# Two eighths of a ternary rounding moved from the attention into the fold ahead of it, and a mixture's tokens and weights turned alternately

## The diff under test

The fold loads the first two eighths of the ternary weights and rounds them beside the value copies of pairs 2 to 5; the statistics of `x`, which stood behind the copies of pairs 5 and 6, are spread over the same four pairs. The run rounds eighth b + 2 beside batch b, so batches 6 and 7 have none beside them. The norm's little chain in the fold stands ahead of the last value copy. The eighths' raw weights use the place of the head weights, which are loaded later, and the rotation's operands lie where the values go afterwards. The turning gets a function of its own, in which weights and tokens alternate, the tokens have four banks, and VectorE alternates between normalizing and taking the low part.

```diff
@@ Norm.vector
-    def vector(self, dve):
+    def vector(self, dve, between=None):
...
         nc.vector.tensor_scalar(t1[:], t0[:], EPS_LN, None, ALU.add).then_inc(self.var_ready, 1)
+        if between:
+            between()
         dve.wait_ge(self.std_ready, 1)
         link(nc.vector.reciprocal(rstd[:], t0[:]))
@@ Attention0.fold
+    EARLY = 2
...
                     for n in range(RAW, NPAIR):
                         sp.wait_ge(f_ready, n - RAW + 1)
                         load(n)
+                        if n == RAW:
+                            ternary.load(sp, 0, self.EARLY)
...
                     setup.rotate(dve)
-                    for n in range(NPAIR):
+                    beside = (lambda: ternary.find_scale(dve, 0), lambda: ternary.round(dve, 0),
+                              lambda: ternary.find_scale(dve, 1), lambda: ternary.round(dve, 1))
+                    for n in range(NPAIR - 1):
                         values_copy(n)
-                        if n in (5, 6):
+                        if 2 <= n < 6:
+                            beside[n - 2]()
                             dve.wait_ge(c.x_loaded, 16)
-                            for t in range(NT // 2 * (n - 5), NT // 2 * (n - 4)):
+                            for t in range(NT // 4 * (n - 2), NT // 4 * (n - 1)):
                                 ins = nc.vector.bn_stats(c.stats[:, t, :], c.X[:, t, :])
                     ins.then_inc(x_stats, 1)
                     dve.wait_ge(x_stats, 1)
-                    norm.vector(dve)
+                    norm.vector(dve, between=lambda: values_copy(NPAIR - 1))
+
+                @block.gpsimd
+                def _(pool):
+                    for i in range(self.EARLY):
+                        ternary.scale(pool, i)
@@ Attention0.run
-                    ternary.load(sp)
+                    ternary.load(sp, self.EARLY, NB)
+                    sp.wait_ge(ternary.cast, NB)
+                    for t, n in ((c.head_w, "a2_w"), (c.head_par, "head_parity")):
+                        sp.dma_start(t[:], c.d[n]).then_inc(c.head_loaded, 16)
...
-                        ternary.find_scale(dve, b)
+                        if b + self.EARLY < NB:
+                            ternary.find_scale(dve, b + self.EARLY)
                         tail(b)
                         if b + 3 < NB:
                             normalize(b + 3)
-                        ternary.round(dve, b)
+                        if b + self.EARLY < NB:
+                            ternary.round(dve, b + self.EARLY)
...
-                        ternary.scale(pool, b)
+                        if b + self.EARLY < NB:
+                            ternary.scale(pool, b + self.EARLY)
@@ turn_high_low, called by ternary_ffn in the place of transpose_x
+    nc, RX = c.nc, 4
...
+        PX = ctx.enter_context(nc.psum_tensor("f0_px", [P, RX, 512], F32))
+        PW = ctx.enter_context(nc.psum_tensor("f0_pw", [P, 2, 1024], BF16))
+        in_turns = lambda weights, tokens: [weights(0), weights(1), tokens(0), tokens(1)] + [
+            part(i) for i in range(2, 6) for part in (weights, tokens)] + [tokens(6), tokens(7)]
...
+                nc.vector.tensor_copy(idb[:], c.ident[:]).then_inc(set_up, 1)
+                norm.vector(dve)
+                for b in range(3):
+                    normalize(b)
+                for b in range(NB):
+                    if b + 3 < NB:
+                        normalize(b + 3)
+                    low_part(b)
...
+                pe.wait_ge(set_up, 1)
+                in_turns(weights, tokens)
...
+                norm.scalar(act)
+                in_turns(weights, tokens)
```

More of the change, by code:

```diff
@@ L124, in __init__, with fold @@
         self.STG, self.PO = ps("staging", [P, 512]), ps("out", [P, 512])
-    def fold(self, d):
+    EARLY = 2
+    def fold(self, d, ternary):
         nc, c, RAW = self.nc, self.c, self.RAW
@@ L137, in fold @@
             PZ, PY, PF = self.STG[:], self.PO[:], self.TR[:].rearrange("p a n -> p (a n)")
-            setup, norm, x_stats = Setup(c, ctx), Norm(c, "n0"), c.sem("x_stats")
+            setup, norm, x_stats = Setup(c, self.VP), Norm(c, "n0"), c.sem("x_stats")
             with nc.Block() as block:
@@ L306, in run @@
             mx, sm, rc = (sb(n, [P, 2, H]) for n in ("mx", "sm", "rc"))
-            ternary.allocate(ctx)
             normed, x_filled, x_copied, scored = sem("normed"), sem("x_filled"), sem("x_copied"), sem("scored")
@@ L1235, in run, with transpose_x @@
         release_retired(self.c)
-def transpose_x(c, name, XT, rows=None, logits=None, low=None, loads=None,
-                before=None, first_loads=None, keep=None):
-    before_dve, before_pe, before_act = before or (lambda eng: None,) * 3
+def transpose_x(c, name, XT, rows=None, logits=None, loads=None, first_loads=None, keep=None):
     norm = Norm(c, f"{name}_norm")
-    split = c.sem(f"{name}_x_split")
     nc = c.nc
@@ L1260, in _ @@
             def _(dve):
-                before_dve(dve)
                 norm.vector(dve)
@@ L1266, in _ @@
                                             ALU.subtract, ALU.mult).then_inc(normed, 1)
[L1267 to L1274, removed]
                 if keep is not None:
@@ L1313, in turn_logits @@
                     ins.then_inc(turned, 1)
-                before_pe(pe)
                 for b in range(NB):
@@ L1319, in _ @@
                     if b >= 2:
-                        pe.wait_ge(copied if low is None else split, b - 1)
+                        pe.wait_ge(copied, b - 1)
                     for k in range(KC):
@@ L1333, in _ @@
                 norm.scalar(act)
-                before_act(act)
                 with act.Fori(0, NB // 2) as i:
@@ L1533, in allocate, with load @@
         N = self.N
-        self.raw, self.m = sb("raw", [P, 2, N, 64], F32), sb("below", [P, N, 64], BF16)
+        self.raw, self.m = self.c.head_w[:].rearrange("p (a g n) -> p a g n", a=2, n=64), sb("below", [P, N, 64], BF16)
         self.r, self.s = sb("rounded", [P, 2, N, 64], BF16), sb("scale", [P, 2, N], BF16)
         self.g, self.gn = sb("sum", [P, N], F32), sb("threshold", [P, N], F32)
-    def load(self, sp):
+    def load(self, sp, first, last):
         n = self.N * 64
-        for i in range(NB):
+        for i in range(first, last):
             if i >= 2:
@@ L1585, in scale, with turn_high_low, _, normalize @@
         g.tensor_tensor(w, w, r, ALU.add).then_inc(self.scaled, 1)
+def turn_high_low(c, ternary, XH, XL, WGU, WP):
+    nc, RX = c.nc, 4
+    norm = Norm(c, "f0_norm")
+    set_up, w_filled, w_copied = c.sem("f0_ident_ready"), c.sem("f0_w_filled"), c.sem("f0_w_copied")
+    normed, x_filled, x_copied, x_split = (c.sem(f"f0_{n}") for n in ("normed", "x_filled", "x_copied", "x_split"))
+    with ExitStack() as ctx:
+        xn = ctx.enter_context(nc.sbuf_tensor("f0_xn", [P, NT, D], F32))
+        idb = ctx.enter_context(nc.sbuf_tensor("f0_ident", [P, P], BF16))
+        PX = ctx.enter_context(nc.psum_tensor("f0_px", [P, RX, 512], F32))
+        PW = ctx.enter_context(nc.psum_tensor("f0_pw", [P, 2, 1024], BF16))
+        in_turns = lambda weights, tokens: [weights(0), weights(1), tokens(0), tokens(1)] + [
+            part(i) for i in range(2, 6) for part in (weights, tokens)] + [tokens(6), tokens(7)]
+        with nc.Block() as block:
+            @block.vector
+            def _(dve):
+                def normalize(b):
+                    for t in range(2 * b, 2 * b + 2):
+                        nc.vector.tensor_scalar(xn[:, t, :], c.X[:, t, :], c.mean[:, t:t + 1], c.rstd[:, t:t + 1],
+                                                ALU.subtract, ALU.mult).then_inc(normed, 1)
+                def low_part(b):
+                    dve.wait_ge(x_copied, b + 1)
+                    cols = slice(b * SQ, (b + 1) * SQ)
+                    nc.vector.tensor_tensor(XL[:, :, cols], PX[:, b % RX, :].rearrange("p (k s) -> p k s", k=KC),
+                                            XH[:, :, cols].bitcast(F32), ALU.subtract).then_inc(x_split, 1)
+                nc.vector.tensor_copy(idb[:], c.ident[:]).then_inc(set_up, 1)
[6 more added lines that the diff above has]
+                    low_part(b)
+            @block.tensor
+            def _(pe):
+                wf = ternary.w[:].rearrange("p g n -> p (g n)")
+                def weights(f):
+                    if f >= 2:
+                        pe.wait_ge(w_copied, f - 1)
+                    for i in range(8):
+                        if f < 4:
+                            at = (4 * f + i % 4) * D + (i // 4) * P
+                        else:
+                            at = 16 * D + (i % 2) * F0 + (4 * (f - 4) + i // 2) * P
+                        ins = nc.tensor.transpose(PW[:, f % 2, i * P:(i + 1) * P], wf[:, at:at + P], idb[:])
+                    ins.then_inc(w_filled, 1)
+                def tokens(b):
+                    pe.wait_ge(normed, 2 * b + 2)
+                    if b >= RX:
```

(43 more changed lines are left out.)

## What the kernel has to compute

```python
x = x + L0_xattn(layernorm(x), ctx_512)          # the fold and the run of Attention0
x = x + L0_ffn(layernorm(x), w_gate_up, w_proj)  # ternary_ffn

def ternary_quant(w_fp32, g=64):
    w = w_fp32.astype(bfloat16)
    w_g = w.reshape(-1, g)
    scale = clip(mean(abs(w_g), axis=-1, keepdims=True), 1e-08, None)
    q = clip(round(w_g / scale), -1, 1)
    w_hat = (q * scale).reshape(w.shape)
    return w + stop_gradient(w_hat - w)

def L0_ffn(x, w_gate_up, w_proj):
    gate, up = split(einsum('bsd,hd->bsh', x, ternary_quant(w_gate_up)), 2, axis=-1)
    h = rms_norm(silu(gate) * up)
    return einsum('bsh,dh->bsd', h, ternary_quant(w_proj))
```

## The kernel as it stood

| | |
|---|---|
| median of 3 runs | 1769.11 us (1769.04 to 1770.54) |
| profiled execution | 1769.62 us, span 1767.8 us |
| TensorE busy over the span | 1599.0 us (90%) |
| VectorE, ScalarE, GpSimd busy | 953.8 us (54%), 560.0 us (32%), 678.4 us (38%) |
| granted TensorE clock, mean of the core | 0.957 |
| granted clock in 72 to 80 us (end of the fold, begin of the run) | 0.81 |
| granted clock in 214 to 224, 224 to 230, 230 to 245, 245 to 250 us | 0.65, 0.50, 0.61, 0.73 |
| TensorE busy in 214 to 224 us | 0.49 us of 10 |

### Its profile

How to read it: one execution, slowest core, us unless ns; L and a number is a source line. 1 busy time by engine, 2 the same in 40 slices (tenths; PEclk the granted TensorE clock), 3 DMA queues, 4 the chain that set the end, 5 groups by cost and what they waited for, 6 DMA issues and landing times. The chain is left out here.

```text
span 1767.8 us, 27369 instructions
## 1 busy us (share of the span) xinstructions
PE 1599.0 (90%) x9922; PEld 1187.0 (67%) x9923; DVE 953.8 (54%) x1687; ACT 560.0 (32%) x1152; POOL 678.4 (38%) x503
## 2 busy tenths in 40 slices
PE   8899878889999999978997979999997946999998
PEld 4466667757788888746764744555555726999998
DVE  2599868845665666473338963233247955222222
ACT  3332244431111111142333645322214532333332
POOL 0045523403444444325751321333331404566654
PEclk9999979989999999998999989999998987999999
DMA  7200000050000000041340020000004045221221
GB/s 209 65 18 28 9 1 0 0 191 2 1 1 1 1 1 1 1 188 57 104 138 30 1 93 19 0 1 1 0 1 191 1 159 178 35 36 33 36 34 12
DMA packets 36875, 82.98 MB, mean 47 GB/s; under 512 B 7312, under 2 KB 24208, under 8 KB 34096
## 3 DMA queue, kind: packets, MB, share of 16 engines
q1 hardware_dynamic: 24304, 62.17, 9.9%
q0 software_dynamic: 12480, 19.57, 5.0%
HBM read 66.10 MB, written 16.53 MB: 47 GB/s over the span
## 5 line engine op out<-in xcount | busy, mean ns | idle before, releaser
L703 PE MATMUL a_staging<-a_xT,a_M 128*128 128x256 f32 x768 | 172.8, 386 | 8.2 <-DVE a_V L847 7.5
L896 POOL TENSOR_TENSOR a_rotated<-a_U,a_V 128x512 f32<-128x512 f32 x96 | 122.4, 1276 | 119.1 <-DVE a_V L847 119.1
L703 PEld LDWEIGHTS a_staging<-a_xT,a_M 128*128 128x128 f32 x768 | 143.4, 193 | 36.3 <-DVE a_V L847 10.3
L2809 PEld LDWEIGHTS f_up<-f_rows_t,f_w_static 128*128 128x128 f32 x1248 | 147.7, 195 | 3.5 <-ACT f_rows_t L2843 1.5
L2809 PE MATMUL f_up<-f_rows_t,f_w_static 128*128 128x128 f32 x1248 | 148.0, 278 | 1.2 <-DVE f_w_static L2874 1.2
L2852 ACT ACTIVATE f_hidden<-f_up,f_w_static 128x128 f32<-128x128 f32 x312 | 88.9, 368 | 179.5 <-PE f_up L2809 179.5
L2820 PE MATMUL f_down<-f_w,f_hidden 128*128 x624 | 141.0, 379 | 0.0
L2776 POOL DMA_INDIRECT out_x<-f_rows_out,f_result_at x39 | 91.9, 2355 | 96.9 <-DVE f_rows_out L2888 96.9
L2820 PEld LDWEIGHTS f_down<-f_w,f_hidden 128*128 128x128 f32 x624 | 115.6, 190 | 14.1
L2888 DVE SCALAR_TENSOR_TENSOR f_rows_out<-f_down,f_list_weights,f_bias_weighted 128x256 f32<-128x256 f32 x39 | 18.9, 484 | 183.1 <-PE f_down L2820 183.1
L1220 POOL TENSOR_TENSOR a_S<-a_S,a_rc 128x1024 f32<-128x1024 f32 x32 | 60.2, 1902 | 129.1 <-DVE a_rc L1176 129.1
(11 more groups left out here) (378 smaller groups left out, 3603.2 us busy)
## 6 DMA issues: line engine op xcount, KB each, us to landing
f_w<-in_f_w SPq DMA_DIRECT2D x8, 1028.0 KB, 12.0
f_w<-in_f_w SPq DMA_DIRECT2D x8, 1024.0 KB, 11.8
a_raw<-in_a_raw SPq DMA_DIRECT2D x8, 768.0 KB, 4.4
a_raw<-in_a_raw SPq DMA_DIRECT2D x8, 576.0 KB, 4.5
f_rows<-f_xn SPq DMA_DIRECT2D x8, 512.0 KB, 2.9
f_rows_back<-f_results SPq DMA_DIRECT2D x8, 512.0 KB, 8.3
f_raw<-in_f_w SPq DMA_DIRECT2D x8, 384.0 KB, 3.2
f_w_expert<-in_f_we SPq DMA_DIRECT2D x1, 2816.0 KB, 10.5
```

Of the source, the lines that this page charges most:

```text
L703: ins = nc.tensor.matmul(self.STG[:, i % 2, ab * SQ:(ab + 1) * SQ], self.M[:, k, ab, ch * P:(ch + 1) * P], xT[:, b % 2, k, :], start=(k == ...
L896: nc.gpsimd.tensor_tensor(QR[:, ch], U[:, u], V[:, u], ALU.add).then_inc(r_done, 1)
L2809: ins = nc.tensor.matmul(PH[:, p, ch * P:(ch + 1) * P], WS[:, p, k * GELU_F + ch * P:k * GELU_F + (ch + 1) * P], XGT[:, p, k * P:(k + 1) * ...
```

## Timing with the edit

The kernel now needs 1.0% less time.

The changed kernel takes 1751.54 us (median of 4 runs, 1750.33 to 1752.51) where the kernel before takes 1769.68 us (4 runs): a ratio of 0.9896, 95% interval [0.9884, 0.9908], 18.1 us less. The forecast was 1754.7 us, 14.4 us less than the first median of before. The profiled execution's span is 1749.3 us, 18.5 us shorter than the one before.

A forecast was written before the change was run, and what follows sets the result against it. TensorE was taken to bound the fold and the run but to stand still around the change; 7.4 (run's end) + 4.3 (turning) + 1.7 (fold) + 1 (clock) = 14.4 us gave 1754.7 us, between 1750.5 and 1759.5 us.

The forecast's parts named there:

- The end of the run: End of the run: the block ends at VectorE's last statistics, not GpSimd's last eighth; 7.4 us go, all on the path.
- The fold: Fold: extra rounding about fits VectorE's 4.90 us gap per pair, TensorE's pace holds; norm's chain leaves the end, about 1.7 us go.
- The forecast's way to a slower kernel: Fold: GpSimd's scaling doubles VectorE's extra work, four pairs overrun by about 5 us each; about 1775 us, chance of slower 0.02.
- The turning: Turning: after its start, fifteen normalizations (7.65 us) and eight low parts follow on VectorE, 16.8 us; 4.3 us go.
- TensorE's clock in the turning: Turning: named among the most uncertain terms, TensorE at half clock may limit instead of VectorE; no size given.
- The clock of the first products: At 245 to 250 us: with the pause shortened, part of the granted clock of 0.73 comes back; 1 us gained.

## Afterwards

### Why the prediction was right on the whole, and where three of its steps missed

The change made the kernel 18.1 us faster (ratio 0.9896, interval [0.9884, 0.9908]) by removing waiting in two places, in nearly equal shares. One: the last eighth of the rounding no longer holds up the end of the run; the 7.43 us from the last statistics to the next stage are gone. Two: the turning of weights and tokens takes 14.16 us in the place of 21.52 us, 7.36 us less. Each part brings its share without the other too: with the new turning, but the rounding put back, the kernel takes 1760.72 us, and with the early rounding, but the turning put back, 1759.46 us, beside 1770.69 us for the kernel before. These gains of 10.0 and 11.2 us add up to more than the whole, in part because both kernels keep the 1.85 us that the fold gave.

That the forecast of 14.4 us came as near was in part luck, as its misses partly cancel. Of the 18.5 us between the two profiled executions, the turning gave 3.1 us more than forecast and the first products' clock 2.2 us less, and 3.0 us came from stretches for which nothing was forecast (0.75 us of first loads, 0.54 us in the run, 1.73 us in later layers).

**The end of the run: right.** The forecast said that GpSimd's passes over the last eighth, which ended 7.4 us after VectorE's last statistics, would leave the path whole. The wait fell from 7.75 to 0.32 us, 7.43 us; with the rounding put back it was 7.76 us again.

**The fold: right in its gain, but one of its terms was mis-sized.** The forecast had the extra rounding go into VectorE's gap of 4.90 us per pair of heads without slowing TensorE, and about 1.7 us saved at the fold's end, where the norm's chain moves ahead of the last copy. The stretch up to the run's first normalization fell by 1.85 us, and by as much (to 50.39 us) in the kernel with the rounding put back; so the rounding cost the fold nothing. After three of the four pairs VectorE had 1.0 to 1.2 us to spare ahead of the next copy; after the fourth it had nothing left, and the next copy still came as it did before (6.29 and 6.28 us behind the last).

By the forecast's own numbers it did not fit: 3.85 us for a search of a scale and 1.4 us of statistics are 5.25 us, against a gap of 4.90 us. It fitted because the search took only 2.36 us in the fold (41.71 to 44.07 us). The 3.85 us came from the run, where the search of before overlapped a pass of GpSimd, as two timeline rows of the kernel before show:

```profile
211.24 1.49 DVE L1565 TENSOR_SCALAR f_sum<-f_scale 128x12 f32<-128x12 bf16 x1
```

```profile
211.05 1.65 POOL L1583 TENSOR_TENSOR f_rounded<-f_rounded,f_w 128x768 bf16<-128x768 bf16 x1
```

The VectorE instruction ends with GpSimd's pass (212.73 and 212.70 us); in the fold it took 0.17 us. There GpSimd starts only at 51.58 us, after the first rounding, and so beside other work of VectorE (the second search, from 56.22 us, meets only the last 0.3 us of its passes). The forecast's way to a slower kernel, GpSimd's scaling doubling VectorE's work, did not come about: beside GpSimd's passes four statistics took 1.41 us (1.40 us without) and a pair's copies 2.36 us, as before. One small instruction that did wait cost nothing (last section). The forecast's 1775 us for that case are four overruns of 5 us less the 14.4 us of gains; without the gains, as its words have it, they would be some 1789 us.

**The turning: the mechanism was right, its size was not.** The forecast said that VectorE sets the new turning's length, which holds, but kept 0.51 us for each normalization and so got 16.8 us from the end of the run's work to the last low part, a gain of 4.3 us; that stretch measured 13.8 us (212.34 to 226.12 us), with one wait of 0.71 us for ScalarE in it where the forecast had the low parts wait for nothing. The missed term is the form of the loop. The 0.51 us came from a hardware loop with addresses in registers; the new function writes the sixteen out, and they follow each other every 0.33 us: 2.7 us less for fifteen. Written out in the kernel before, with nothing else changed, they shortened the turning from 21.52 to 18.85 us. The runs give the rest of the 7.36 us in steps, in this order: with written-out normalizations, VectorE alternating and four banks, but all weights turned first, the turning takes 16.69 us, and with weights and tokens alternating 14.16 us. So 2.67 us are the loop's form, 2.16 us VectorE's alternation and the banks together, and 2.53 us the alternation of weights and tokens (single executions; TensorE began some of these turnings at half and some at full clock, worth some 0.3 us by the next paragraph). With two banks instead of four it takes 15.33 us, 1.2 us more. The price was in sight in the trace before: four written-out normalizations of the same shape took 1.38 us at the start of the run.

**TensorE's clock in the turning: the doubt was unfounded.** With the rounding put back TensorE spent the first 8 us of the turning at half clock, and the turning took 14.47 us, 0.3 us more. VectorE was the limit in both.

**The clock of the first products: wrong in sign.** The forecast took 1 us of gain from a shorter pause of TensorE ahead of the turning. In fact the mixture became 1.16 us longer, as the next rows show. The windows view of the kernel before and of the changed kernel (us, busy time and instructions of TensorE, its weight loads, VectorE, ScalarE and GpSimd, granted clock, DMA share, GB/s):

```profile
244.75:247.50 2.75, 2.75 (x7) 2.17 (x8) 0.00 (x0) 1.76 (x2) 0.00 (x0) 0.50 0.00 0
```

```profile
226.82:232.50 5.68, 5.68 (x13) 4.45 (x14) 1.09 (x2) 2.60 (x4) 1.02 (x1) 0.50 0.00 0
```

TensorE ran the first products at its lower level (1.2 GHz) for 5.68 us, against 2.75 us before, and the mixture's first block of tokens took 27.78 us in the place of 26.63 us: that is the whole 1.16 us. The shorter pause ahead of the turning did not carry over: behind the tokens TensorE stands still again before the first product, for 3.36 us (2.31 us before), while VectorE takes the last low parts. With transposes that nobody reads in that pause the first products ran at full clock and the first block took 25.27 us. So the half clock cost 2.5 us there. The kernel as a whole did not get measurably faster by it (ratio 0.9892 against 0.9896); in its profiled execution the clock fell in the mixture's second block, which took 28.92 us in the place of 27.34 us. It did so too with the rounding put back and the pause left unfilled (28.90 us), so that the filling caused it is not shown.

Why the clock stayed down twice as long after the change is open; the length of that pause does not tell. With the early rounding and the old turning the pause was 2.29 us, as before, and the first products ran at half clock for 5.67 us; with weights turned first it was 2.07 us, and half clock lasted some 3.5 us.

**What stays open.** The stretches above, of the fold, the run, the turning and the mixture, account for 16.0 of the 18.5 us between the two profiled executions. The rest is 0.75 us of first loads, which vary as much among kernels with the same fold, and 1.73 us spread over layers that the change does not touch. Whether that second part belongs to the change was not settled.

### What to carry to other kernels

Before a time of a looped instruction is carried over to code that writes it out, look for the same instruction written out elsewhere in the trace: start to start, not its duration. The same holds for a time that was taken beside another engine's work: look whether that engine works at the new place too. Where one engine works off a tail while all others wait at a barrier, look for an earlier place at which that engine idles; here the tail's whole 7.4 us were gained. A clock gained by a shorter pause has to be followed through to the next pause, for it may be lost again there.

### What the runs showed of the hardware that was not expected

In a VectorE loop over one 128x256 float32 instruction each turn took 0.18 us more than the same instruction written out (0.51 against 0.33 us from start to start), although the instruction itself lasted 412 ns in the loop and 410 ns written out. The Trainium skill, Advanced Engine Details and Errata, section Control Flow Timing, gives about 51 ns for an unconditional branch and about 108 ns for a compare with a branch; their sum of 159 ns, if a turn has one of each, is an estimate near the measured 0.18 us, but no run here took the loop apart.

The clock came back after different times at the same place. After the pause ahead of the first product TensorE worked for 2.75 us at half clock before and 5.68 us after the change, and for 5.67 us in a kernel whose pause (2.29 us) was as long as before the change (2.31 us).

A small VectorE instruction beside GpSimd waited for it. In the fold of the changed kernel the first instruction of the norm's chain, 0.18 us long in the kernel before, took 1.28 us and ended with GpSimd's last pass (69.36 + 1.64 = 71.00 us). The timelines of GpSimd and of VectorE:

```profile
69.36 1.64 POOL L1589 TENSOR_TENSOR f_w<-f_w,f_rounded 128x768 bf16<-128x768 bf16 x1
```

```profile
69.76 1.28 DVE L95 TENSOR_TENSOR tmp<-stats 128x16 f32<-128x16 f32 x1
71.08 0.19 DVE L96 TENSOR_TENSOR tmp<-stats 128x16 f32<-128x16 f32 x1
```

It cost nothing: the last value copy started 1.16 us after TensorE began its product (71.10 and 72.26 us), the lag that the copy of pair 5 has too (60.04 and 61.20 us). The Trainium skill, SBUF — State Buffer, section Who interferes with whom, says that the port pair which VectorE shares with GpSimd is an exclusive lock, so that the loser waits; the 1.28 us that end with GpSimd's pass agree.
